# Value products of all eight heads in one TensorE visit, with the scores of the last four heads in front of them

**Profile.** One profiled execution on the slowest core, in us unless ns is written; L12 is line 12 of the kernel. 1 busy time (PEld: TensorE's weight loads), 2 busy tenths in 40 slices (PEclk: granted clock), 3 DMA queues, 4 the chain that ended last, 5 costly groups with the idle time before them and its releaser, 6 DMA issues.

```text
span 4438.9 us, 90701 instructions
## 1 busy us (share of the span) xinstructions
PE 4231.1 (95%) x28864; PEld 2596.5 (58%) x28864; DVE 3510.5 (79%) x8101; ACT 3091.3 (70%) x6997; POOL 2222.5 (50%) x3208
## 2 busy tenths in 40 slices
PE   5999999999999999699999999999999999999997
PEld 2223232323233222478788788887778878788886
DVE  3898989898888895477777777777788888888886
ACT  1687777777777787366767767677677676776764
POOL 6545454545545440355545555454455555555552
PEclk7899999999999999799999999999999999999999
DMA  2000000000000000110000000001111010110100
GB/s 83 11 11 20 11 21 11 23 9 23 9 24 17 6 16 13 50 30 28 21 27 22 24 28 22 25 24 35 33 38 31 28 33 28 34 32 28 33 23 27
DMA packets 133218, 112.49 MB, mean 25 GB/s; under 512 B 22344, under 2 KB 130716, under 8 KB 132764
## 3 DMA queue, kind: packets, MB, share of 16 engines
q1 hardware_dynamic: 128428, 106.15, 7.8%
q10 hardware_dynamic: 4336, 0.54, 0.1%
HBM read 70.46 MB, written 27.26 MB: 22 GB/s over the span
## 4 chain that ended last, share of the span: by engine, by line
PE 55%; DVE 2%; POOL 1%; ACT 1%; issue 1%; DMA 0%; SPq 0%; POOLq 0%; DVEq 0%; ACTq 0%
PE l_psum L906 11%; PE l_psum L907 11%; PE l_psum L908 11%; PE l_psum L1060 6%; PE l_psum L1086 5%; PE l_psum L1069 5%; PE l_psum L1048 3%; PE l_psum L1075 2%; PE l_psum L1101 1%; PE l_psum L1027 1%; DVE l_probs L1259 0%; POOL l_work_a L1369 0%; DVE l_x_out L1326 0%; POOL l_rot L1372 0%; DVE l_w L1223 0%
## 5 line engine op out<-in xcount | busy, mean ns | idle before, releaser
L477 DVE TENSOR_REDUCE a_row_max<-a_psum 128x1 f32<-128x512 f32 x2048 | 1304.8, 682 | 94.4 <-PE a_psum L363 80.1
L431 ACT ACTIVATE a_probs<-a_psum 128x512 f32<-128x512 f32 x2048 | 1131.8, 606 | 350.3 <-PE a_psum L379 347.3
L363 PE MATMUL a_psum<-a_stacks 48*128 48x512 f16 x2048 | 682.9, 387 | 8.6 <-DVE a_row_max L477 7.1
L379 PE MATMUL a_psum<-a_stacks 50*128 50x512 f16 x2048 | 650.5, 382 | 17.6 <-ACT a_probs L431 14.8
L386 PE MATMUL a_psum<-a_probs,a_v_ones 128*17 128x512 f32 x4096 | 539.0, 598 | 0.0
L379 PEld LDWEIGHTS a_psum<-a_stacks 50*128 50x128 f16 x2048 | 151.6, 93 | 643.3 <-issue 542.3
L1183 ACT ACTIVATE l_probs<-l_probs,l_neg_max 128x256 f32<-128x256 f32 (+1 forms) x1024 | 496.7, 490 | 11.0 <-DVE l_neg_max L1259 11.0
L1369 POOL TENSOR_TENSOR l_work_a<-l_work_a,l_work_b 128x512 f32<-128x512 f32 x256 | 394.6, 1541 | 185.5 <-DVE l_work_a L1249 183.7
L1176 ACT COPY l_probs_t<-l_psum 128x512 f32<-128x512 f32 (+1 forms) x512 | 284.7, 556 | 291.1 <-PE l_psum L1069 285.4
L1259 DVE CUSTOM_DVE_ANT_0 l_probs<-l_psum,b_mask 128x256 f32<-128x256 f32 (+1 forms) x1024 | 355.0, 403 | 123.8 <-PE l_psum L1060 122.5
L1361 POOL TENSOR_TENSOR l_inv_norm<-l_clipped,b_exponent 128x16 f32<-128x16 f32 x128 | 375.4, 2933 | 10.7
(11 more groups left out here) (146 smaller groups left out, 9809.9 us busy)
## 6 DMA issues: line engine op xcount, KB each, us to landing
l_x<-x_scratch SPq DMA_DIRECT2D x128, 128.0 KB, 4.7
l_rope<-rope_scratch SPq DMA_DIRECT2D x128, 128.0 KB, 4.1
a_x_in<-x SPq DMA_DIRECT2D x8, 1024.0 KB, 5.4
a_x_res<-x SPq DMA_DIRECT2D x8, 1024.0 KB, 5.4
x_scratch<-a_x_out SPq DMA_DIRECT2D x64, 128.0 KB, 1.7
x_scratch<-l_x_out SPq DMA_DIRECT2D x64, 128.0 KB, 3.9
l_x_in<-x_scratch SPq DMA_DIRECT2D x64, 128.0 KB, 4.4
out<-l_x_out SPq DMA_DIRECT2D x64, 128.0 KB, 1.7
```

Source lines behind the costliest of these rows:

```text
L363: pe.matmul(max_banks[s.n % 3], stacks[rows, s.slot, 0, pair, s.t * P:(s.t + 1) * P], stacks[rows, s.slot, 1, pair, s.part * HALF:(s.part ...
L379: pe.matmul(score_banks[s.n % 3], k_rows, q, start=True, stop=True).then_inc(scores_ready, 1)
L431: act.activation(probs[:, s.n % (2 * GRP)], score_banks[s.n % 3], ACT.Exp, scale=float(INV_SCALE)).then_inc(probs_ready, 1)
L477: dve.tensor_reduce(row_max[:, s.part, s.j, s.t:s.t + 1], max_banks[s.n % 3], AX.X, ALU.max, negate=True)\
```

**Starting point.**

| | before |
|---|---|
| median of 3 runs | 4438.82 us (4437.38 to 4440.46) |
| the profiled execution, its own time | 4440.72 us |
| its span in the trace | 4438.9 us |
| PE (TensorE matmul) busy | 4231.1 us, 95% |
| PEld (weight load) busy | 2596.5 us, 58% |
| DVE (VectorE) busy | 3510.5 us, 79% |
| ACT (ScalarE) busy | 3091.3 us, 70% |
| POOL (GpSimd) busy | 2222.5 us, 50% |
| mean granted TensorE clock | 0.982 of full speed |

**Computes.**

```python
def _layer(x, wqkv, qs, ksc, wo, lg, lb, w1, b1, w2, b2):
    h = shift_token(x)
    q, k, v = jnp.split(h @ wqkv, 3, axis=-1)           # to 8 heads of 64
    q = l2norm(q) * qs
    k = l2norm(k) * ksc
    q, k = rotary_xpos(q, k)
    o = local_attention(q, k, v)                        # softmax over own and previous window
    x = x + o @ wo
    h = layer_norm(shift_token(x)) * lg + lb
    a, g = jnp.split(h @ w1 + b1, 2, axis=-1)
    x = x + (a * gelu(g)) @ w2 + b2
    return x
```

**Change tried.** Two entries of the list move. The scores of the last four heads go behind the value projection, and the value products of the first four heads go behind them, directly in front of the value products of the last four. Nothing is computed otherwise, and no buffer or semaphore is added.

```diff
@@ plan_layers
         add("spread", s - 3)
         add("exp", s - 2, 0)
         add("exp", s - 2, 1)
-        add("attend", s - 3, 0)
         if phase == 3:
             add("mlp_out", s - 11)
         add("p_transpose", s - 3, 3)
         add("rope_sin", s - 1)
-        add("window_scores", s - 2, 1)
         if phase == 3:
             add("finish_mean", s - 11)
         add("ln_transpose", s - 5)
         add("load", s + 2)
         add("bias", s - 8)
         add("project_v", s - 2)
+        add("window_scores", s - 2, 1)
+        add("attend", s - 3, 0)
         add("attend", s - 3, 1)
         if phase == 0:
             add("finish", s - 11)
```

**After the run.** The edit cost 0.92% of the run time.

| | before | after |
|---|---|---|
| median | 4438.97 us (4437.38 to 4440.46, 4 runs) | 4475.03 us (4473.6 to 4488.83, 4 runs) |
| span of the profiled execution | 4438.9 us | 4471.8 us |
| PE busy | 4231.1 us, 95% | 4198.9 us, 94% |

The ratio is 1.0092, with a 95% interval of 1.0079 to 1.0105: the changed kernel is slower by 36 us, 33 us in the two spans compared here.

A forecast was written before the change was run, and what follows sets the result against it. TensorE's own order was taken to bound the kernel. Terms: 90 us idle plus 11 us MLP waits, minus 56 us saved switches and 10 us old waits and smaller effects, about +35 us; predicted 4472 us, range 4436 to 4498.

The forecast's parts named there:

- TensorE is busy almost without a break: In the layers, TensorE's largest wait was said to sum to only 7.2 us, so its own order prices the change.
- The next transposes come 1.35 us after the spread: Transposes into the bank ScalarE's l_inv_rows copy empties: TensorE ready at +0.41, idle 0.94 us, 96 steps, 90 us lost.
- 0.44 us saved per iteration: Each of 128 tile steps: fewer switches between half-tile products and full-tile transposes save 0.44 us, 56 us in all.
- two entries of 0.18 us: Two entries per tile step from spread transposes into value products: 0.59 us against 0.41 us after full-tile work, 0.36 us saved.
- 0.08 us for going back: Estimated saving per tile step for returning from half-tile products to full-tile transposes, added to 0.36 us.
- 0.35 us of new wait for the score bank: Every fourth step, the MLP output product comes 1 us sooner after the first scores and may wait: 32 steps, 11 us.
- About 10 us of old waits and smaller effects gone: TensorE: an estimated 10 us saved, including perhaps half of the 7.2 us of old waits.
- The late scores keep their slack: Last scores, their maxima and exponentials come under 1 us later against the transposes that follow, with slack left.
- The other side of the forecast, near 4422 us: Copy overlapped in most steps, or switches cost over 0.44 us: 56 us saved, about 40 us waits; faster by over 0.2%: 0.10.

**Why the prediction was right.**

The forecast was slower, 4472 us; measured were 4475.03 us. The main cause of the loss is the one it named: the first value products, about 1 us of TensorE work, had hidden ScalarE's copy of `l_inv_rows` out of the transpose bank, and with them gone TensorE waits for that copy before it can write the next transposes into the same bank, in the 98 of 128 iterations in which nothing else stands there. (In the other 30, mlp_out, the output products of the MLP, fills the gap.) The wait went from 4.0 us (8 times) to 74.8 us (98 times). Exchanging only the first value products and the transposes behind them, in the iterations without mlp_out of the kernel before, made the same wait, 73.3 us, and took 4504.42 us, 66 us more than the kernel before beside it. Below, a visit is a run of products of one kind, and the stretch is the time from the start of the spread transposes to the start of the transposes behind the last value products.

- *TensorE is busy almost without a break, its largest wait sums to 7.2 us, so its order sets the time.* The conclusion is right. The 7.2 us leave out the first 19 iterations; over all of them the largest sum was 15.4 us, a wait for GpSimd that hardly changed (14.1 us after). The stretch grew in the iterations without mlp_out from 6.04 to 6.49 us in the median (0.36 us in the mean, 35 us in all), the other 30 iterations lost 5 us of theirs, and the rest of the iteration stayed at 13.3 us. That makes 31.5 of the 33 us between the two spans.
- *The next transposes come 1.35 us after the spread, 0.94 us of it idle, in 96 iterations: 90 us.* Right: 1.33 us in the median, 0.92 us of it idle, in 98 iterations: 90 us. They start 0.05 us after the copy ends, and the copy starts 0.70 us after the spread, as it did before. A copy's length and what releases it can be read off the old trace, though it cost nothing there.
- *0.44 us saved per iteration by fewer entries into visits of half-tile products (scores and value products), which use half the rows or half the columns of TensorE.* The size was right, its split was not. It was told as two entries of 0.18 us and 0.08 us for going back. Joining the two value visits alone, with the scores left where they were, gave 0.33 us (6.04 us, plus the 0.92 us of idle time, less the 6.63 us measured). Moving the scores of the last four heads alone gave 0.14 us in the iterations without mlp_out. Together that is 0.47 us, and 6.04 + 0.92 - 0.47 = 6.49 us is what the changed kernel shows. Scores placed in front of value products save less, since their visit takes 1.07 us there (from its start to the next visit's) against 1.06 us in front of a full-tile transpose: the border between two kinds of half tiles costs as much as one to a full tile. On this the Trainium skill, TensorEngine Tiling (Array Packing), section Tiling Modes, Key Properties, says that changing the tiling mode drains the engine, and not merely changing the tile. The traces agree as far as times can show it: the border between the two modes saves nothing, with its 1.07 us, and the joined visit of one mode takes 1.90 us for what two visits did in 2.05 us.
- *With mlp_out, 0.35 us of new wait for the score bank in each of 32 iterations, 11 us.* Roughly right: there are 30 of them, and TensorE's wait for the maxima in front of an MLP product went from 3.0 us (2 times) to 15.1 us (31 times), 12 us more. With the saving the forecast leaves these iterations 0.09 us shorter each; they were 0.17 us shorter in the mean.
- *About 10 us of old waits and smaller effects gone.* Right by luck more than by reading. The waits of the late scores for VectorE, 8.2 and 10.3 us over the whole pass, vanished, but the prediction had read only from 2200 us on and so named one of them, at 7.2 us, and took half of it. Where the rest of its 10 us would come from it did not say. It was also lucky in the total: its terms make +35 us, its forecast is 33 us above the kernel before, and of the 36 us measured only 31.5 us lie between the pass's first and last spread, where its terms apply.
- *The late scores keep their slack.* Right for the changed kernel: ScalarE's waits for the maxima rose from 11.0 to 155.8 us, yet TensorE's time behind this stretch stayed at 13.3 us an iteration. It is little slack. With the value projection moved up as well, in front of the transposes that had waited, the waits for ScalarE's copies were nearly gone and the stretch fell to 5.61 us, but the MLP's products then waited 50.9 us in total for the late maxima: 4460.81 us.

The other side of the forecast, near 4422 us, needed the copy to be overlapped. The half of the change that leaves it overlapped, the scores of the last four heads moved alone, took 4412.46 us, ratio 0.9941 (0.9924 to 0.9958). The other half, the value products moved alone, took 4519.74 us with the same wait of 74.8 us, so the late scores are not the cause of the loss.

**What to carry to other kernels.**

Before moving work out of a gap between two uses of one PSUM bank, find the copy that empties the bank, and add up from the old trace when it ends: work that seems free to move may be what hides it (here 1.02 us of value products hid a copy of 0.59 us that starts 0.70 us after the transposes). One list that orders all engines moves every engine's share of an entry; a new place has to be checked on the engines that copy and reduce, not on TensorE alone. With the waiting transposes moved behind the value projection in the changed kernel, TensorE's wait for the first copy was gone, but ScalarE came later to the next one: 4441.65 us, where 4380 to 4396 us had been expected. Joining the two visits of one tile shape was worth 0.33 us here, less than the 0.92 us of one exposed copy.

**What was not expected of the hardware.**

Two visits of half-tile products of different kinds (64 rows by 128 columns, then 128 rows by 64 columns) side by side save nothing at their border, 1.07 us against 1.06 us, while thirty-two products of one kind take 1.90 us in one visit instead of 1.02 + 1.03 us in two.

A wait can cost more than its own length. With the value products alone moved, most iterations without mlp_out grew by 0.59 us; five at the starts of the two layers grew by 1.9 to 2.4 us. In these the granted clock went from 1.00 to 0.50 (1.2 GHz) for 3.4 us, shortly after TensorE had stood 1.06 to 1.57 us for the copy and, in four of them, another 0.78 to 1.06 us for VectorE.
